# Factorized interaction network in f32: a first layer in three rounded products, and another division of the later work between the engines

**Profiler page.** The page is one execution under the profiler, slowest core; times in us unless marked ns, Lnnn a source line. Parts: engine busy times, 40 slices in busy tenths (PEclk is TensorE's granted clock), DMA queues, the critical chain, the costliest instruction groups (busy, mean ns, idle before and its releaser), DMA issues.

```text
span 1278.8 us, 19202 instructions
## 1 busy us (share of the span) xinstructions
PE 1230.5 (96%) x4856; PEld 911.5 (71%) x4856; DVE 981.1 (77%) x3206; ACT 659.9 (52%) x2218; POOL 811.9 (63%) x777
## 2 busy tenths in 40 slices
PE   2699999999999999999999999999999999999997
PEld 1477777777777777777777777777777777777777
DVE  2688888888887388888888887388888888887482
ACT  1455555555555255555555555255555555554361
POOL 1477666767676267666776776267766676766272
PEclk9899999999999999999999999999999999999996
DMA  9711222221111111122222111111122222210000
GB/s 217 216 38 39 59 61 61 62 61 56 45 39 47 53 51 36 53 60 61 61 61 61 49 49 38 53 54 38 39 59 61 60 62 61 56 53 21 6 1 2
DMA packets 70094, 72.19 MB, mean 56 GB/s; under 512 B 32366, under 2 KB 39903, under 8 KB 69855
## 3 DMA queue, kind: packets, MB, share of 16 engines
q1 hardware_dynamic: 63312, 67.63, 19.2%
q10 hardware_dynamic: 6671, 3.34, 1.3%
HBM read 69.86 MB, written 1.05 MB: 55 GB/s over the span
## 4 chain that ended last, share of the span: by engine, by line
PE 95%; DMA 2%; ACTq 1%; issue 1%; POOL 0%; ACT 0%; DVE 0%; POOLq 0%; DVEq 0%
PE p L410 23%; PE p L411 23%; PE p L412 23%; PE o_p L387 15%; PE y_p L437 6%; PE g_p L424 5%; DMA gs<-w 2%; ACTq L252 1%; ACTq L248 0%; POOL su L230 0%; ACT tm L269 0%; ACT w1h L291 0%; POOL tm L217 0%; DVE acc L349 0%; POOL hs L236 0%
## 5 line engine op out<-in xcount | busy, mean ns | idle before, releaser
L349 DVE SCALAR_TENSOR_TENSOR acc<-p,xn,acc 128x128 f32<-128x128 f32 x2688 | 740.7, 340 | 198.2 <-PE p L412 196.7
L269 ACT ACTIVATE tm<-p,xn 128x128 f32<-128x128 f32 x2048 | 584.4, 368 | 529.1 <-PE p L412 479.0
L410 PE MATMUL p<-w1h,o0h 128*128 128x512 f32 (+1 forms) x1280 | 625.9, 489 | 26.8 <-DVE o0l L331 13.8
L411 PE MATMUL p<-w1l,o0h 128*128 128x512 f32 (+1 forms) x1280 | 499.8, 390 | 0.0
L412 PE MATMUL p<-w1h,o0l 128*128 128x512 f32 (+1 forms) x1280 | 499.6, 390 | 0.0
L230 POOL TENSOR_TENSOR su<-su,tm 128x512 f32<-128x512 f32 x256 | 342.6, 1338 | 242.5 <-ACT tm L269 242.4
L410 PEld LDWEIGHTS p<-w1h,o0h 128*128 128x128 f32 x1280 | 241.4, 189 | 140.9 <-issue 63.4
L411 PEld LDWEIGHTS p<-w1l,o0h 128*128 128x128 f32 x1280 | 242.3, 189 | 99.0 <-issue 52.2
L412 PEld LDWEIGHTS p<-w1h,o0l 128*128 128x128 f32 x1280 | 241.4, 189 | 52.8
L226 POOL TENSOR_TENSOR su<-tm 128x512 f32<-128x512 f32 x128 | 185.0, 1445 | 131.5 <-ACT tm L269 131.1
L387 PE MATMUL o_p<-z,w0s 117*128 117x512 f32 (+1 forms) x448 | 230.8, 598 | 14.3 <-DVE z L326 14.3
(11 more groups left out here) (17 smaller groups left out, 131.3 us busy)
## 6 DMA issues: line engine op xcount, KB each, us to landing
xs<-xr SPq DMA_DIRECT2D x640, 78.0 KB
xa<-xr SPq DMA_DIRECT2D x96, 78.0 KB
xd<-xt SPq DMA_DIRECT2D x256, 9.8 KB, 1.7
xn<-xt SPq DMA_DIRECT2D x1, 2418.0 KB, 16.4
gs<-w ACTq DMA_DIRECT2D x4, 512.0 KB, 22.9
out<-gs SPq DMA_DIRECT2D x3, 160.0 KB, 2.0
out<-y SPq DMA_DIRECT2D x3, 160.0 KB, 2.0
gs<-w ACTq DMA_DIRECT2D x1, 448.0 KB, 23.8
```

What stands on the lines that cost most here:

```text
L269: mul = act.activation(tm[:, k, S * j:S * j + S], p_p[g % RING][:, S * j:S * j + S], ACT.Copy, scale=xn[:, b, i:i + 1])
L349: dve.scalar_tensor_tensor(out=dst, in0=src, scalar=xn[:, b, i:i + 1], in1=dst if n else b1row[:, :], op0=ALU.mult, op1=ALU.add)\
L410: pe.matmul(dst, high, wh, start=True, stop=False)
L411: pe.matmul(dst, high, wl, start=False, stop=False)
```

**Old kernel.**

| | before |
|---|---|
| time, median of 3 runs | 1281.29 us (1280.64 to 1281.99) |
| the profiled execution's own time | 1280.59 us |
| its span | 1278.8 us |
| PE busy | 1230.5 us (96%) |
| DVE busy | 981.1 us (77%) |
| POOL busy | 811.9 us (63%) |
| ACT busy | 659.9 us (52%) |
| mean granted TensorE clock | 0.986 |
| ACT: mean of one copy of a block's sum over d | 0.444 us |
| ACT: mean of one split of a first-layer chunk (128x512) | 0.708 us |
| POOL: mean of one addition in place (128x512) | 1.338 us |

**Computes.**

```python
# x: [1024, 39, 16] = (b, i, d);  CIN sizes 128, 128, 128
x0 = xk = x
outs = []
for idx, s in enumerate([128, 128, 128]):
    w = weights[idx].reshape(39, fk, s)        # fk: 39, then 128, 128
    out = einsum('bid,bjd,ijs->bsd', x0, xk, w) + bias[idx][None, :, None]
    outs.append(out)
    xk = out
y = sum(concatenate(outs[1:], axis=1), axis=-1)   # [1024, 256], f32
```

**Patch.**

- The first layer's weights and pair tiles are split into rounded high and low parts (`w0h`, `w0l`, `zh`, `zl`), and each tile is three rounded products instead of one in f32. The high part of a tile is made by ACT (`make_high`), the low part by DVE (`make_low`).
- ACT empties six of the ten groups (24 of 39 fields) instead of four; DVE the other four.
- POOL now only adds the six scaled groups. The rest of a block's sum is done by three DVE additions (`fold`), at the next block's groups 6, 7 and 8, and the sum over d and its copy come two blocks behind instead of one.
- DVE makes a pair tile eight slots ahead of where its chunk's tables start, ACT its high part six and DVE its low part four ahead; TensorE uses it three slots after.
- The last layer runs in five batches instead of four, six fields in a slot.

```diff
@@
...
 FX = F + 1
-BATCHES = (40, 40, 40, 8)
+BATCHES = (32, 32, 32, 24, 8)
 ENDS = [sum(BATCHES[:k + 1]) for k in range(len(BATCHES))]
...
 NQ = -(-F // 4)
-ACT_GROUPS = (1, 3, 6, 8)
+ACT_GROUPS = (0, 2, 3, 5, 7, 8)
 DVE_GROUPS = tuple(q for q in range(NQ) if q not in ACT_GROUPS)
...
 ZR = 3
-POOL_OPS = 6
+ADDS = len(ACT_GROUPS) - 1
 SLOTS = BPC * NQ
...
@@
...
-PE_PAIRS = {9 + 4 * t: t for t in range(NT)}
-DVE_PAIRS = {4 * t: t for t in range(NT)}
-PE_G = 7
-PE_LAYER2 = {9 + n: range(5 * n, min(5 * n + 5, F)) for n in range(8)}
-ACT_O0 = 3 * NQ + 6
-DVE_O0 = 3 * NQ + 7
-ACT_Y2 = 17
-ACT_G = 8
+
+
+def plan(early, first):
+
+    table = {first + 3 * t: (1, t) for t in range(NT)}
+    table.update({(c - 1) * SLOTS + early + 4 * t: (c, t) for c in range(2, NCH) for t in range(NT)})
+    return table
+
+
+DVE_PAIRS, ACT_HIGH, DVE_LOW, PE_PAIRS = plan(-8, 2), plan(-6, 3), plan(-4, 5), plan(3, 11)
+PE_G = 4
+PE_LAYER2 = {18 + n: range(6 * n, min(6 * n + 6, F)) for n in range(7)}
+ACT_O0, DVE_O0 = 30, 31
+DVE_FOLDS = (6, 7, 8)
+ACT_G = 5
+ACT_Y2 = 25
...
@@
...
         w2s = sb("w2s", [128, F, S])
-        w0s = sb("w0s", [R3, NT, S])
+        w0h = sb("w0h", [R3, NT, S], f32r)
+        w0l = sb("w0l", [R3, NT, S], f32r)
         bias = sb("bias", [128, 3])
...
@@
...
         z = sb("z", [R3, ZR, CH])
+        zh = sb("zh", [R3, ZR, CH], f32r)
+        zl = sb("zl", [R3, ZR, CH], f32r)
         o0h = sb("o0h", [128, 2, CH], f32r)
...
         tm = sb("tm", [128, len(ACT_GROUPS), HB])
-        su = sb("su", [128, HB])
-        hs = sb("hs", [128, 2, S])
-        acc = sb("acc", [128, 2, 2, S])
+        y2 = sb("y2", [128, YB])
+        parts = sb("parts", [128, 2, 6, S])
+        hs = sb("hs", [128, 2 * S])
         o1t = sb("o1t", [128, 2, S])
         gs = sb("gs", [128, FX, YB])
-        y2 = sb("y2", [128, YB])
         w1raw = gs[:, 0:F, 0:S]
+        w0s = gs[0:R3, 0:NT, S:2 * S]
         w0b = tm[0:R3, 0:2, :].rearrange("p a b -> p (a b)")[:, 0:NT * S].rearrange("p (t s) -> p t s", t=NT)
...
@@
...
             for b in range(NB):
-                n = b * POOL_OPS
-                pool.wait_ge(t_ready, 4 * b + 2)
-                pool.tensor_tensor(su[:, :], tm[:, 0, :], tm[:, 1, :], ALU.add).then_inc(pool_done, 1)
-                for k in (2, 3):
-                    pool.wait_ge(t_ready, 4 * b + k + 1)
-                    pool.wait_ge(pool_done, n + k - 1)
-                    pool.tensor_tensor(su[:, :], su[:, :], tm[:, k, :], ALU.add).then_inc(pool_done, 1)
-                pool.wait_ge(pool_done, n + 3)
-                pool.tensor_tensor(hs[:, :, :].rearrange("p a s -> p (a s)"), su[:, 0:2 * S], su[:, 2 * S:4 * S],
-                                   ALU.add).then_inc(pool_done, 1)
-                pool.wait_ge(pool_done, n + 4)
-                pool.wait_ge(mac_done, (b + 1) * ND)
-                pool.tensor_tensor(hs[:, :, :], hs[:, :, :], acc[:, b % 2, :, :], ALU.add).then_inc(pool_done, 1)
-                pool.wait_ge(pool_done, n + 5)
+                total = parts[:, b % 2, 0:4, :].rearrange("p f s -> p (f s)")
                 if b >= 2:
-                    pool.wait_ge(g_summed, b - 1)
-                pool.tensor_tensor(o1t[:, b % 2, :], hs[:, 0, :], hs[:, 1, :], ALU.add).then_inc(pool_done, 1)
+                    pool.wait_ge(o1t_ready, b - 1)
+                pool.wait_ge(t_ready, (ADDS + 1) * b + 2)
+                pool.tensor_tensor(total, tm[:, 0, :], tm[:, 1, :], ALU.add).then_inc(pool_done, 1)
+                for k in range(2, ADDS + 1):
+                    pool.wait_ge(t_ready, (ADDS + 1) * b + k + 1)
+                    pool.wait_ge(pool_done, b * ADDS + k - 1)
+                    pool.tensor_tensor(total, total, tm[:, k, :], ALU.add).then_inc(pool_done, 1)
...
@@
...
+            def make_high(c, t):
+                u, p = c * NT + t, rows_of(t)
+                act.wait_ge(z_ready, u + 1)
+                if u >= ZR:
+                    act.wait_ge(z_used, u - ZR + 1)
+                act.activation(zh[0:p, u % ZR, :], z[0:p, u % ZR, :], ACT.Copy).then_inc(zh_ready, 1)
+
             def split_o0(c):
...
@@
...
                 if b:
-                    act.wait_ge(pool_done, (b - 1) * POOL_OPS + max(k, 1))
+                    act.wait_ge(pool_done, (b - 1) * ADDS + max(k, 1))
                 elif k == 0:
...
@@
...
-            for q in range(NW):
+            act.wait_ge(w0_ready, 2)
+            act.activation(w0h[:, 0:NT - 1, :], w0s[:, 0:NT - 1, :], ACT.Copy).then_inc(w0h_ready, 1)
+            p = rows_of(NT - 1)
+            act.activation(w0h[0:p, NT - 1, :], w0s[0:p, NT - 1, :], ACT.Copy).then_inc(w0h_ready, 1)
+            for q, tiles in enumerate(((0, 1, 2), (3, 4), (5, 6), (), ())):
+                for t in tiles:
+                    make_high(0, t)
+                if q == 3:
+                    act.wait_ge(bias_in, 48)
+                    split_o0(0)
                 act.wait_ge(w1_in[q], 16)
                 act.activation(w1h[:, w1_part(q), :], w1raw[:, w1_part(q), :], ACT.Copy).then_inc(w1h_ready, 1)
-                if q == 2:
-                    act.wait_ge(bias_in, 48)
-                    split_o0(0)
             act.wait_ge(b2_ready, 1)
...
@@
...
                     b, q = c * BPC + slot // NQ, slot % NQ
+                    if c * SLOTS + slot in ACT_HIGH:
+                        make_high(*ACT_HIGH[c * SLOTS + slot])
+                    if q in ACT_GROUPS:
+                        scale_group(b, q)
                     if slot == ACT_Y2 and c * BPC in ENDS:
                         finish_y2(ENDS.index(c * BPC))
-                    if q == ACT_G and b:
-                        if b == 1:
+                    if q == ACT_G and b >= 2:
+                        if b == 2:
                             for k in range(NW):
                                 act.wait_ge(w1l_ready[k], 1)
-                        copy_g(b - 1)
-                    if q in ACT_GROUPS:
-                        scale_group(b, q)
+                        copy_g(b - 2)
                     if slot == ACT_O0 and c + 1 < NCH:
                         split_o0(c + 1)
+            copy_g(NB - 2)
             copy_g(NB - 1)
...
@@
...
                 if u >= ZR:
+                    dve.wait_ge(zl_ready, u - ZR + 1)
+                dve.tensor_tensor(z[0:p, u % ZR, :], xs[0:p, t, :], xa[0:p, c % 2, :], ALU.mult).then_inc(z_ready, 1)
+
+            def make_low(c, t):
+
+                u, p = c * NT + t, rows_of(t)
+                dve.wait_ge(zh_ready, u + 1)
+                if u >= ZR:
                     dve.wait_ge(z_used, u - ZR + 1)
-                dve.tensor_tensor(z[0:p, u % ZR, :], xs[0:p, t, :], xa[0:p, c % 2, :], ALU.mult).then_inc(z_ready, 1)
+                dve.tensor_tensor(zl[0:p, u % ZR, :], z[0:p, u % ZR, :], zh[0:p, u % ZR, :].bitcast(f32),
+                                  ALU.subtract).then_inc(zl_ready, 1)
+
+            def fold(b, step):
+
+                half = parts[:, b % 2, :, :].rearrange("p f s -> p (f s)")
+                if step == 0:
+                    dve.wait_ge(pool_done, (b + 1) * ADDS)
+                    dve.wait_ge(o1t_ready, b)
+                    dve.tensor_tensor(hs[:, :], half[:, 0:2 * S], half[:, 2 * S:4 * S], ALU.add).then_inc(hs_ready, 1)
+                elif step == 1:
+                    dve.wait_ge(hs_ready, 2 * b + 1)
+                    dve.wait_ge(mac_done, (b + 1) * ND)
+                    dve.tensor_tensor(hs[:, :], hs[:, :], half[:, 4 * S:6 * S], ALU.add).then_inc(hs_ready, 1)
+                else:
+                    dve.wait_ge(hs_ready, 2 * b + 2)
+                    if b >= 2:
+                        dve.wait_ge(g_summed, b - 1)
+                    dve.tensor_tensor(o1t[:, b % 2, :], hs[:, 0:S], hs[:, S:2 * S], ALU.add).then_inc(o1t_ready, 1)
...
@@
...
                     n = DVE_FIELDS.index(i)
-                    src, dst = p_p[g % RING][:, S * j:S * j + S], acc[:, b % 2, n % 2, :]
-                    if n == 0 and b >= 2:
-                        dve.wait_ge(pool_done, (b - 2) * POOL_OPS + 5)
+                    src, dst = p_p[g % RING][:, S * j:S * j + S], parts[:, b % 2, 4 + n % 2, :]
                     if n == 1:
...
@@
...
                 make_pairs(0, t)
+                if t == 0:
+                    dve.wait_ge(w0h_ready, 2)
+                    for a, b, p in ((0, NT - 1, R3), (NT - 1, NT, rows_of(NT - 1))):
+                        dve.tensor_tensor(w0l[0:p, a:b, :], w0s[0:p, a:b, :], w0h[0:p, a:b, :].bitcast(f32),
+                                          ALU.subtract).then_inc(w0l_ready, 1)
+                else:
+                    make_low(0, t - 1)
+            make_low(0, NT - 1)
             low_weights(dve, 0)
...
@@
...
                 for slot in range(SLOTS):
-                    if c + 1 < NCH:
-                        if slot in DVE_PAIRS:
-                            make_pairs(c + 1, DVE_PAIRS[slot])
-                        if slot == DVE_O0:
```

(37 more changed lines are left out.)

**After the run.** The edit cost 12.3% of the run time.

| | before | changed |
|---|---|---|
| time, median | 1281.64 us (1280.64 to 1283.11) | 1440.3 us (1434.15 to 1442.8) |
| ratio | | 1.123, interval 1.119 to 1.127 |
| profiled span | 1278.8 us | 1441.0 us |
| PE, DVE, ACT, POOL busy | 96, 77, 52, 63% | 89, 87, 70, 63% |
| mean granted TensorE clock | 0.986 | 0.951 |

What follows compares the result with a forecast made beforehand. The prediction took TensorE to bound the kernel: 1281 us less 35 us saved in the first layer gives 1246 us, and 4 us of stalls make 1250 us, range 1243 to 1268 us.

Steps and rivals of the forecast that it cites:

- TensorE bounds the kernel, and its work falls by 35 us: First layer on TensorE: 224 tiles each save 0.155 us, 0.86 to about 0.705 us, all on the chain of waits.
- The forecast's sum of 1246 us: Whole kernel: 1281 us before, less 35 us saved on TensorE's first layer, before any stalls.
- 4 us of stalls: TensorE waiting now and then for banks that ACT and DVE have not emptied: 4 us over the kernel.
- ACT at 96 to 98% of TensorE's time would run the banks dry: Per block, ACT rises from about 5.1 to 8.5 us, so TensorE's five banks run dry now and then.
- DVE at 8.4 us a block: DVE per block: 15 macs at 0.276 us, 3.5 tile operations at 0.82 us, folds at 1.1 us.
- 0.82 us each: DVE's price for one tile operation, 3.5 of them per block, taken from the profile before.
- the three folds at 1.1 us together: DVE's additions for the rest of a block's sum, estimated at 1.1 us per block.
- TensorE's forecast of 8.66 us: TensorE per block without last-layer products: from about 8.93 to 8.66 us.
- The rival that was named: ACT and DVE need 9 us or more per block, TensorE waits 38 us or more: about 1286 us; slower 0.06.

**Why the prediction was wrong.**

**TensorE bounds the kernel, and its work falls by 35 us: right as far as it went.** A tile of the first layer went from 0.86 us to three products of 0.23 us on the chain. With POOL's additions cut to 16 of 512 columns and everything else of the change kept, the kernel took 1254.5 us, against 1280.5 us for the kernel before, measured beside it. The forecast's sum of 1246 us and its 4 us of stalls would have been 4.5 us short there, and its range of 1243 to 1268 us would have held.

**ACT at 96 to 98% of TensorE's time would run the banks dry: not the cause.** With the short additions ACT was busy 1015 us, as in the changed kernel (1011.5), and the time was 1254.5 us. Nor did POOL hold ACT back: in the changed kernel ACT's scalings waited 0.5 us in all for POOL. ACT itself waited 238.5 us for DVE's pair tiles in the changed kernel, and 33.6 us with the short additions. TensorE's second-layer products waited 1.2 us for ACT and 114.8 us for DVE.

**DVE at 8.4 us a block: this step failed.** Tile operations (the pair tile and its low part) were put at 0.82 us each, their mean of before, and the three folds at 1.1 us together; neither price had a term for waiting on POOL. Measured per block: the tile operations (240.0 + 229.9)/128 = 3.67 us instead of 2.87, the folds (102.2 + 70.0 + 132.2)/128 = 2.38 instead of 1.1, and DVE in all 1254.6/128 = 9.8 us. TensorE's forecast of 8.66 us no longer set the pace.

**The main cause.** A DVE operation that reads two SBUF tensors and starts while a POOL addition runs is in nearly every case held until that addition has ended: of the pair tiles all 93 that started so took 1.27 to 1.80 us, the 131 others 0.67 to 0.69 us. The change made 832 such operations out of 224, beside a POOL that is busy 63% of the time with additions of 1.4 us. That cost DVE 314.7 us of busy time (1254.6 against 939.9 us with POOL's additions on 16 columns) and the kernel 186 us (1440.3 against 1254.5), more than the whole loss of 159 us. On 256 columns the kernel took 1257.3 us. DVE's macs, which have PSUM and one SBUF input, took 338 to 343 ns in all of these. The Trainium skill, "SBUF — State Buffer", section "SBUF: two separate sides", calls the port pair that the two engines share an exclusive lock for the whole instruction; the trace agrees in that a fold of 128 columns, 0.29 us with POOL out of the way, had a median of 1.27 us.

**It could have been read from the profile before.** Pair tiles showed 819 ns on average, 681 as their median and 1797 as the longest; 23 of the 224 took over 1300 ns. The mean was taken as the price of one more such operation. It was the mean of free operations and some held ones, at the old places in the order. In the changed kernel the low part of one tile and the product of the next stand side by side, and the three folds stand among POOL's additions of the next block. The rival that was named (DVE and ACT at 9 us a block or more, 1286 us) had the right engine in DVE, though it blamed ACT too, and a much too small price.

**Each part costs alone, and the two together more than their sum.** The three-term first layer without the new division took 1330.3 us (+50), the new division without it 1327.7 (+47), both 1440.3 (+159, where the two alone add to +97). The first adds 224 operations of two SBUF inputs to a DVE at 77%, the second takes 1024 macs from DVE (about 0.276 us each, 282 us) but puts 384 folds there, which took 304 us in the changed kernel, 323 us in the new division alone and 143 us with the short additions. Neither part was run alone with the short additions, so what the holding costs each of them in time is not shown.

**TensorE's clock fell too; what that cost in time is not shown.** The granted clock was 0.951 on average, against 0.986 before and 0.991 with the short POOL additions. TensorE was busy 1278.2 us against 1196.4 us with the short additions, for the same products. The timeline of TensorE in the changed kernel (start us, us; idle before in brackets), and then the busy times of one stretch of it (its length, PE, PEld, DVE, ACT, POOL, the granted clock, DMA's share and GB/s):

```profile
...
635.97 0.51 PE L471 MATMUL p<-w1h,o0h 128*128 128x512 f32 x1 [2.05 <-DVE parts L394]
...
636.78 0.62 PE L471 MATMUL p<-w1h,o0h 128*128 128x512 f32 x1
637.19 0.63 PE L472 MATMUL p<-w1l,o0h 128*128 128x512 f32 x1
...
640.42 0.39 PE L471 MATMUL p<-w1h,o0h 128*128 128x512 f32 x1
...
```

```profile
...
632.00:640.00 8.00, 5.95 (x19) 4.17 (x18) 7.97 (x17) 5.21 (x19) 4.52 (x4) 0.80 0.00 1
...
```

TensorE was idle for 2.05 us. The three products after that still step by 0.23 to 0.35 us, those from 636.78 on by 0.41 to 0.43 us, and those from 640.42 on by 0.23 again. The granted clock from 632 to 640 us was 0.80 on average, and within that from 636.8 to 640.2 us 0.50, the lower of its two levels (1.2 GHz). DVE was busy in 7.97 of the 8 us, so there the slower products need not have cost anything. The four executions of the changed kernel go from 1434.15 us at a mean clock of 0.966 to 1442.8 us at 0.951, which shows that the two move together and not which drives which.

**What to carry to other kernels.**

Before work goes to DVE, split its operations by their inputs: those with PSUM or one SBUF tensor run beside POOL undisturbed, those with two SBUF tensors can each cost what is left of POOL's instruction as well, whatever their own width. Look at the median and the longest of such a group as well as its mean, and price an added one at its held length where POOL has work queued. A DVE that is "busy" may be held; the sign is one shape with two lengths.

**What the runs showed of the hardware that was not expected.**

- How steeply the loss depends on POOL's length: 1254.5 us with additions of 0.31 us, 1257.3 with 0.87 us, 1440.3 with 1.42 us (means of one). Of the 315 us for which DVE was held more with the longest than with the shortest, 41 were left at 0.87 us.
- What an operation loses depends on where it starts under POOL's addition more than on its width. The last fold (128 columns) went from 291 to 1033 ns on average, the first (256) from 416 to 798, the second, of the same width and right in front of the last, only from 414 to 547, and a pair tile (512) from 684 to 1072.
- What is left after POOL's addition ends is nearly fixed: 0.55 us for 512 columns, 0.28 for 256, 0.15 for 128.
- The waiting goes both ways. In the kernel before, 40 of the 224 pair tiles started within 0.05 us after a POOL operation and took 0.67 to 0.68 us all the same; it was the POOL operation that became longer, with a median of 1.85 us. In the changed kernel 30 of the first folds took 0.41 us under an addition that took 1.93. Of the changed kernel's 640 additions, the 405 that started with more than 0.1 us left of a two-input DVE operation had a median of 1.55 us, the others 1.29.
- POOL still pays less than DVE: an addition in place took 1338 ns on average before and 1416 ns after, beside nearly four times as many DVE operations with two SBUF inputs.
